# Four stacked graph layers on eight cores: inputs stored by pair, the first weights issued by ScalarE, row constants later, another form of the normalisation, and a new static order of steps

## The chip, the cores and the metric

The kernel runs on the 8 cores of one Trainium2 chip. Every core does the same work on its own 8 graphs and exchanges nothing with the others. The metric is the device time of one launch in microseconds, as the slowest core has it; the median of the runs counts.

## What is computed

64 graphs of 128 nodes with 256 features pass through four layers; `adj` is a 0/1 integer matrix per graph. Cut to what matters:

```python
# layer 0: 8 heads of 32, softmax over masked scores, 4 hops
q, k, v = x@Wq.T+bq, x@Wk.T+bk, x@Wv.T+bv
pros = softmax(where(adj == 0, -16384, q_h @ k_h.T)); z = v_h
for _ in range(4): z = 0.9 * pros @ z + 0.1 * v_h
x = layernorm(x + z)
# layer 1: one head
w = softmax(where(adj == 0, -inf, (x@Wq) @ (x@Wk).T / 16)); x = layernorm(x + (w @ (x@Wv)) @ Wo + bo)
# layer 2: 8 heads
h = softmax(where(adj == 0, -inf, q_h @ k_h.T / sqrt(32))) @ v_h; x = layernorm(x + h@Wo + bo)
# layer 3: sums over the incoming edges of each of 4 labels, then a gated unit
out = relu(concat_d(mean over adj == d of x) @ Wd.T + bd)
r, z = sigmoid(out@Wri.T + x@Wrh.T + b), sigmoid(out@Wzi.T + x@Wzh.T + b)
n = tanh(out@Wni.T + bni + r * (x@Wnh.T + bnh)); x = layernorm((1-z)*n + z*x)
```

## The kernel before

Each core treats its 8 graphs as 4 pairs, written @0 (or nothing), @1, @2, @3. Each pair has two PSUM banks of its own, A and B, and its own set of SBUF tiles. A projection is done in split precision: an operand is written as hi + lo in fp32r, and three products are summed, so a projection of a pair is 12 matmuls (`project`, L333, and `natural`, L344). Weights arrive as fp32 and are split on the chip: the step `split.j` is a copy on ScalarE (L579) and a subtraction on VectorE (L759). Group 3 (q2, k2, v2, wo2), group 4 and group 5 are 128x2048 each, group 6 is 128x1024, and groups 0 to 2 (k0, q0, v0) are 128x512.

Nothing plans at run time. Every engine walks a hand-written list, `ORDER`, of tokens `step.part@pair`; an engine takes them strictly in that order, and each step first waits on counting semaphores for what it reads (`finished(pair, engine, step)`). A step that is not ready holds everything behind it on its engine. The steps that matter below:

- x0: xT_hi copied on ScalarE (L587), xT_lo subtracted on VectorE (L785), after the load of xT
- k0, q0, v0: projections of layer 0 on TensorE; ScalarE adds the bias of k and q (L594), VectorE that of v (L807)
- s0.0 to s0.3, fill0, max0, exp0, rec0, e0, p0: scores (L367), mask (L795), row maximum (L798), exponential with row sum (L600), reciprocal (L802), scaling on GpSimd (L716), transposition (L374) and its copy to SBUF on ScalarE (L606); four parts per pair, two heads' worth each
- hop0.0 to hop0.7 and back0: attention hops (L381, copied by ScalarE, L611) and the transposition back
- absent: GpSimd turns adj into the mask (L712); xv: VectorE adds x to 0.1 v (L817), after the load of x
- y, bn, agg, eps, pow, nrm: residual sum and normalisation; pow is on GpSimd (L724), nrm on VectorE (L841); then n1, n2, n3: TensorE transposes the result (L356)
- sc, sh: the scaled and shifted copy on GpSimd (L733, L736) for the next residual
- l1w: products of layer-1 weights on TensorE (L422); rows: bo1 and bo2 are added into row constants on VectorE (L781)
- mixt, nrm3 (L964), store: the end of a pair

The normalisation is

```python
for g in range(G):
    a = nc.vector.tensor_scalar(p.y[:, g, :], p.y[:, g, :], p.mv[:, g, 0:1], p.rstd[:, g:g + 1],
                                ALU.subtract, ALU.mult)
```

All loads are issued by SyncE in the order of its list. The row constants are one load of 8 rows broadcast to 128 partitions (1 MiB) and one of 2 rows (0.25 MiB). xT, x, adj and adjT are read from arrays stored by graph, through rearranged views, so that one contiguous run in DRAM is 512 bytes (xT, adj, adjT) or 1 KiB (x).

Of the kernel before, what the change touches and what calls it, by code (L numbers as in the profile page):

```python
# [1010 lines left out]
```

## Time and profile before

| | us |
|---|---|
| median of 3 runs | 245.64 |
| lowest and highest run | 244.05 and 255.33 |
| profiled execution, span of the slowest core (core 5) | 242.2 |
| spans of the 8 cores | 238.1 to 242.2 |
| PE, DVE, ACT, POOL busy on core 5 | 216.5, 189.3, 163.4, 77.4 |

The span runs from the first to the last instruction of a core; the time of a run also holds what lies around it. No separate run time is given for the profiled execution: its span is 1.9 us under the lowest run and 3.4 us under the median. PE is TensorE (PEld its weight loads), DVE VectorE, ACT ScalarE, POOL GpSimd, SP SyncE with the queue that issues loads.

### The profile page before, as it was taken

Reading aid. Unit: us, or ns where it says so; the run is one execution under the profiler, and the core shown is the slowest. Engines: PE = TensorE matmul, PEld = TensorE weight load, DVE = VectorE, ACT = ScalarE, POOL = GpSimd, SP = SyncE. Lnnn points to the kernel's source line nnn. Section 1 sums busy time; section 2 is a strip of 40 time slices with the busy share of each in tenths; the row PEclk is TensorE's granted clock in tenths of the full one; section 3 lists DMA queues with packets and bytes.
Section 4 is the critical chain, followed back from the end, with each engine's and each line's share of the span. In section 5 each row is a group of like instructions: output and inputs, shape, how many; then the busy total and the mean of one; then the engine's idle time right before and its main releaser. Section 6 shows DMA issues by size and latency. Waiting matters only on the chain.

```text
span 242.2 us, 5654 instructions; the slowest of 8 cores (238.1 to 242.2 us)
## 1 busy us (share of the span) xinstructions
PE 216.5 (89%) x2182; PEld 191.7 (79%) x2182; DVE 189.3 (78%) x448; ACT 163.4 (67%) x526; POOL 77.4 (32%) x82
## 2 busy tenths in 40 slices
PE   7692988999889799999799898999999999999960
...
DVE  1325689799989869778798899999958467799885
ACT  3335379999979564868599898998762844542630
...
GB/s 93 289 226 251 279 318 200 0 3 3 0 4 3 0 3 3 0 5 0 0 3 1 3 0 3 0 5 0 0 3 0 3 0 0 3 1 24 55 53 43
DMA packets 8346, 11.38 MB, mean 47 GB/s; under 512 B 768, under 2 KB 6912, under 8 KB 7808
## 3 DMA queue, kind: packets, MB, share of 16 engines
...
q14 instruction: 9, 0.07, 0.1%
...
## 4 chain that ended last, share of the span: by engine, by line
PE 49%; DVE 19%; ACT 12%; SPq 7%; DMA 6%; issue 3%; POOL 3%; POOLq 0%; ACTq 0%
PE bank_A L333 12%; PE bank_B L333 8%; DMA w_in<-in_weights 6%; ACT E L600 6%; DVE y L841 4%; PE bank_A L526 4%; PE bank_A L344 4%; PE bank_B L526 4%; PE bank_A L356 3%; SPq L291 2%; DVE nmax L798 2%; PE bank_B L344 2%; DVE bank_A L795 2%; POOL E L716 2%; PE bank_B L381 2%
## 5 line engine op out<-in xcount | busy, mean ns | idle before, releaser
L716 POOL TENSOR_TENSOR E<-E,rsum 128x512 f32<-128x512 f32 x32 | 36.1, 1136 | 55.6 <-DVE rsum L802 55.5
L600 ACT ACTIVATE E<-bank_B,nmax 128x128 f32<-128x128 f32 x64 | 23.9, 459 | 0.9 <-DVE nmax L798 0.9
L600 ACT ACTIVATE E<-bank_A,nmax 128x128 f32<-128x128 f32 x64 | 23.6, 436 | 0.9 <-DVE nmax L798 0.9
L333 PE MATMUL bank_A<-xT_hi,w_hi 128*128 128x256 f32 x64 | 18.9, 314 | 2.2 <-DVE w_lo L759 2.2
L367 PE MATMUL bank_A<-kT,qT 32*128 32x128 f32 x128 | 19.8, 287 | 0.4 <-ACT E L600 0.4
L724 POOL TENSOR_TENSOR rstd<-var,minus_half 128x2 f32<-128x2 f32 x12 | 8.9, 743 | 34.8 <-DVE var L837 34.7
L367 PE MATMUL bank_B<-kT,qT 32*128 32x128 f32 x128 | 19.8, 287 | 0.0
L727 POOL TENSOR_TENSOR rstd<-var,minus_half 128x1 f32<-128x1 f32 x8 | 4.5, 564 | 46.7 <-DVE var L956 46.7
L367 PEld LDWEIGHTS bank_A<-kT,qT 32*128 32x128 f32 x128 | 15.8, 186 | 4.0 <-issue 2.4
L841 DVE TENSOR_SCALAR y<-y,mv,rstd 128x256 f32<-128x256 f32 x24 | 15.7, 695 | 3.7 <-POOL rstd L724 3.7
L333 PE MATMUL bank_A<-xT_hi,w_lo 128*128 128x256 f32 x64 | 18.1, 301 | 0.0
L600 ACT ACTIVATION_READ_ACCUMULATOR E<-bank_B,nmax 128x1 f32 x64 | 18.0, 299 | 0.0
L333 PE MATMUL bank_B<-xT_hi,w_hi 128*128 128x256 f32 x64 | 16.9, 287 | 0.0
L600 ACT ACTIVATION_READ_ACCUMULATOR E<-bank_A,nmax 128x1 f32 x64 | 16.8, 277 | 0.0
L333 PE MATMUL bank_B<-xT_hi,w_lo 128*128 128x256 f32 x64 | 16.5, 280 | 0.0
L367 PEld LDWEIGHTS bank_B<-kT,qT 32*128 32x128 f32 x128 | 15.8, 186 | 0.0
L333 PEld LDWEIGHTS bank_A<-xT_hi,w_hi 128*128 128x128 f32 x64 | 13.3, 208 | 2.6 <-DVE w_lo L759 2.5
L619 ACT ACTIVATE xT_hi<-bank_A,col 128x256 fp32r<-128x256 f32 x24 | 12.3, 569 | 3.7 <-PE bank_A L356 3.6
L333 PE MATMUL bank_A<-xT_lo,w_hi 128*128 128x256 f32 x64 | 13.7, 298 | 0.0
L344 PE MATMUL bank_A<-w_hi,xT_hi 128*128 128x256 f32 x32 | 9.5, 316 | 4.6 <-ACT kT L594 4.6
L795 DVE COPY_PREDICATED_SCALAR bank_A<-absent,fill 128x512 f32 x16 | 11.9, 743 | 2.1 <-PE bank_B L367 1.9
L759 DVE TENSOR_TENSOR w_lo<-w_in,w_hi 128x512 fp32r<-128x512 f32 (+2 forms) x7 | 11.0, 1570 | 3.2 <-ACT w_hi L579 3.2
...
## 6 DMA issues: line engine op xcount, KB each, us to landing
...
```

Source lines behind the costliest of these rows:

```text
L333: mm = nc.tensor.matmul(bank[:, oc * GN:(oc + 1) * GN], a, b, start=first and i == 0 and (last or oc == 0), stop=last and i == len(terms) ...
L344: mm = nc.tensor.matmul(bank, a, b, start=i == 0, stop=i == len(terms) - 1)
L356: mm = nc.tensor.transpose(bank[:, c * GN + g * P:c * GN + (g + 1) * P], t[:, g, c * P:(c + 1) * P], ident[:])
L367: mm = nc.tensor.matmul(bank[:, at:at + P], p.qT[hs, c, ns], p.kT[hs, c, ns], start=True, stop=True)
L526: mm = nc.tensor.matmul(p.BA[part % 2][:, :], a[:, kc, g * P:(g + 1) * P], w[:, n:n + 2, kc, :], start=kc == 0 and j == 0, stop=kc == NC - ...
L600: a = nc.scalar.activation(p.E[:, part].rearrange("p g c n -> p (g c) n")[:, k], p.AB[part % 2][:, k * P:(k + 1) * P], ACT.Exp, bias=p.nma ...
L619: a = nc.scalar.activation(to[:, c, :], p.A[:, c * GN:(c + 1) * GN], ACT.Identity, bias=colc(f"beta{L - 1}", c), scale=colc(f"gamma{L - 1} ...
L716: nc.gpsimd.tensor_tensor(e, e, p.rsum[:, part].unsqueeze(2).to_broadcast([P, SB, P]), ALU.mult).then_inc(mine, 1)
L724: nc.gpsimd.tensor_tensor(p.rstd[:], p.var[:], minus_half[:], ALU.pow).then_inc(mine, 1)
L759: nc.vector.tensor_tensor(group(w_lo, part), group(w_in, part), group(w_hi, part).bitcast(F32), ALU.subtract).then_inc(mine, 1)
L795: nc.vector.copy_predicated(s, m, f).then_inc(mine, 1)
L841: a = nc.vector.tensor_scalar(p.y[:, g, :], p.y[:, g, :], p.mv[:, g, 0:1], p.rstd[:, g:g + 1], ALU.subtract, ALU.mult)
```

## The change

Five things are changed.

1. x, xT, adj and adjT are laid out by pair on the host, with each partition's data contiguous. The two loads of xT per pair become one.
2. The weights of k0, q0 and v0 are issued by ScalarE at the very start, no longer by SyncE.
3. The load of the row constants is cut in two: bv0 alone (128 KiB broadcast) stays early; the other 7 rows and the 2 further ones come after x@1. On VectorE v0 waits for bv0 alone, and `rows` moves back in its list.
4. nrm becomes a scalar_tensor_tensor that reads rstd as a broadcast operand. The step `cols` is written with four instructions that cover what eleven did.
5. All five lists are new, and 16 matmuls on the identity stand ahead of the first projection where 22 did.

```diff
-WARM_UP = 22
+WARM_UP = 16
...
     "tensor": [
-        "k0 k0@1 q0 v0 q0@1 s0 s0.1 v0@1 l1w s0.2 s0.3 k0@2 q0@2 s0@1 s0.1@1 p0 k0@3 q0@3 p0.1 v0@2 s0.2@1 s0.3@1",
+        "k0 q0 k0@1 v0 q0@1 v0@1 s0 s0.1 s0@1 s0.1@1 l1w s0.2 s0.3 k0@2 q0@2 s0.2@1 v0@2 s0.3@1 s0@2 k0@3 p0",
+        "s0.1@2 q0@3 p0@1 v0@3 p0.1 p0.2 s0@3 p0.1@1 p0.2@1 s0.1@3 p0.3@1 p0.3 s0.2@2 s0.3@2 hop0 hop0@1 hop0.1",
...
+        "hop0@2 hop0.7 hop0.1@2 p0.1@3 back0.4@1 back0@2 back0.6 back0.5@1 back0.7 back0.1@2 p0.2@3 p0.3@3",
+        "hop0.6@1 hop0.2@2 hop0.7@1 hop0.3@2 back0.2@2 back0.6@1 hop0@3 hop0.4@2 hop0.1@3 n1 back0.3@2 back0@3",
...
     "scalar": [
-        "x0 split x0@1 split.1 split.2 k0 q0 x0@2 x0@3 k0@1 q0@1 exp0 exp0.1 l1w split.3 k0@2 exp0.2 exp0.3 q0@2",
-        "p0 exp0@1 exp0.1@1 k0@3 p0.1 split.5 p0.2 p0.3 exp0.2@1 exp0.3@1 q0@3 hop0 p0@1 p0.1@1 hop0.1 exp0@2",
-        "p0.2@1 p0.3@1 exp0.1@2 hop0@1 hop0.2 hop0.1@1 split.4 hop0.3 exp0@3 hop0.2@1 exp0.1@3 hop0.3@1 hop0.4",
-        "hop0.5 exp0.2@2 exp0.3@2 hop0.6 p0@2 hop0.7 hop0.4@1 p0.1@2 split.6 p0.2@2 p0.3@2 hop0.5@1 hop0@2",
+        "x0 split split.1 x0@1 split.2 k0 k0@1 x0@2 x0@3 q0 q0@1 exp0 exp0.1 exp0@1 l1w exp0.1@1 k0@2 split.3 q0@2",
+        "exp0.2 exp0.3 exp0.2@1 p0 k0@3 exp0.3@1 q0@3 p0@1 exp0@2 p0.1@1 p0.1 exp0.1@2 p0.2 p0.3 p0.2@1 p0.3@1",
+        "exp0@3 hop0@1 hop0 hop0.1 hop0.1@1 exp0.1@3 exp0.2@2 hop0.2 hop0.2@1 hop0.3 hop0.3@1 exp0.3@2 p0@2 hop0.4",
+        "hop0.5 exp0.2@3 p0.1@2 p0.2@2 hop0.4@1 p0.3@2 exp0.3@3 hop0.5@1 hop0@2 hop0.6 hop0.7 hop0.1@2 p0@3 p0.1@3",
+        "p0.2@3 p0.3@3 hop0.6@1 hop0.2@2 split.5 hop0@3 hop0.3@2 hop0.4@2 hop0.7@1 hop0.1@3 hi1 t1 hop0.2@3",
...
     "gpsimd": [
-        "absent absent@1 e0 absent@3 e0.1 e0.2 e0.3 e0@1 absent@2 e0.1@1 e0.2@1 e0.3@1 e0@2 e0.1@2 e0.2@2 e0.3@2",
-        "e0@3 pow e0.1@3 e0.2@3 pow@1 e0.3@3 sc e1 sc@1 sh pow.1 pow@2 e1@1 sc@2 sh@1 pow.1@1 pow@3 sc@3 e1@2",
-        "sh@2 sc.1 pow.1@2 sh@3 e2 e1@3 e2.1 e2.2 sh.1 e2.3 pow.1@3 sc.1@1 e2@1 e2.1@1 e2.2@1 e2.3@1 pow.2 sc.1@2",
+        "absent@1 absent absent@2 absent@3 e0@1 e0 e0.1 e0.2 e0.3 e0.1@1 e0.2@1 e0.3@1 e0@2 e0@3 e0.1@2 e0.2@2",
+        "e0.3@2 e0.1@3 e0.2@3 e0.3@3 pow sc pow@1 e1 pow@2 sh sc@1 sc@2 e1@1 sh@1 pow.1 sc.1 pow@3 e1@2 sc@3",
+        "pow.1@1 sh@3 sc.1@1 sh@2 pow.1@2 e2 e1@3 e2.1 e2.2 sh.1 e2.3 pow.1@3 sc.1@2 sc.1@3 e2@1 e2.1@1 e2.2@1",
+        "e2.3@1 pow.2 e2@2 e2.1@2 sh.1@1 e2.2@2 e2.3@2 pow.2@1 e2@3 sh.1@2 e2.1@3 e2.2@3 sh.1@3 e2.3@3 pow.2@2",
...
     "vector": [
-        "x0 split x0@1 split.1 split.2 v0 x0@2 fill0 max0 fill0.1 max0.1 v0@1 xv rec0 cols rec0.1 x0@3 fill0.2",
+        "x0 split split.1 x0@1 split.2 v0 x0@2 x0@3 v0@1 fill0 max0 fill0.1 max0.1 fill0@1 max0@1 fill0.1@1 xv",
+        "max0.1@1 rec0 rec0.1 rec0@1 fill0.2 max0.2 fill0.3 l1w max0.3 rec0.1@1 v0@2 fill0.2@1 rec0.2 max0.2@1",
...
     "sync": [
-        "xt w.0 xt@1 col w.1 w.2 adj row adj@1 xt@2 xt@3 l1 x x@1 adj@2 adj@3 w.3 x@2 x@3 w.4 adjt w.5 w.6 adjt@1",
+        "xt xt@1 col bv adj xt@2 xt@3 adj@1 l1 adj@2 adj@3 w.3 x x@1 row x@2 x@3 w.4 adjt w.5 w.6 adjt@1 adjt@2",
...
-                for c in range(NC):
-                    sp.dma_start(pairs[it].xT[:, c].rearrange("p (g n) -> p g n", g=G), xt_v[it][:, c]).then_inc(pairs[it].xt_loaded, 16)
+                sp.dma_start(pairs[it].xT[:], xt[it]).then_inc(pairs[it].xt_loaded, 16)
...
+                if step == "bv":
+                    sp.dma_start(row[:, 0:1], rows[0:1].unsqueeze(0).to_broadcast([P, 1, D])).then_inc(bv_loaded, 16)
...
         @block.scalar
         def _(act):
+            for j in range(3):
+                i = SLOT[GROUPS[j][0]]
+                act.dma_start(w_in[:, i:i + 1], weights[:, i:i + 1]).then_inc(w_loaded[j], 16)
...
-                        a = nc.vector.tensor_scalar(p.y[:, g, :], p.y[:, g, :], p.mv[:, g, 0:1], p.rstd[:, g:g + 1],
-                                                    ALU.subtract, ALU.mult)
+                        a = nc.vector.scalar_tensor_tensor(p.y[:, g, :], p.y[:, g, :], p.mv[:, g, 0:1],
+                                                           p.rstd[:, g:g + 1].to_broadcast([P, D]), ALU.subtract, ALU.mult)
```

## Rows read from the trace of the kernel before

**Rows 1.** Spans and mean granted clock of two of the eight cores.
```profile
core 2: 238.1 us, clock 0.979
...
core 5: 242.2 us, clock 0.971
```

**Rows 2.** The page, parts 1 and 2: busy time, and tenths in 40 slices.
```profile
PE 216.5 (89%) x2182; PEld 191.7 (79%) x2182; DVE 189.3 (78%) x448; ACT 163.4 (67%) x526; POOL 77.4 (32%) x82
...
PE   7692988999889799999799898999999999999960
...
DVE  1325689799989869778798899999958467799885
ACT  3335379999979564868599898998762844542630
```

**Rows 3.** Windows of core 5: busy us (instructions) by engine, PEclk, DMA share, GB/s.
```profile
24.00:30.00 6.00, 5.61 (x26) 4.71 (x24) 3.48 (x14) 2.54 (x16) 1.45 (x2) 0.78 0.95 274
36.00:42.00 6.00, 5.01 (x31) 5.04 (x32) 5.93 (x9) 6.00 (x34) 2.38 (x2) 0.72 0.58 219
138.00:144.00 6.00, 6.00 (x52) 5.88 (x52) 5.86 (x17) 6.00 (x32) 2.04 (x2) 1.00 0.00 0
```

**Rows 4.** Timeline of ACT, core 5: start us, us, engine line, tile [idle before].
```profile
7.16 0.63 ACT L579 ACTIVATE w_hi<-w_in 128x512 fp32r<-128x512 f32 x1 [1.59 <-DMA w_in<-in_weights]
...
21.67 0.63 ACT L587 ACTIVATE xT_hi<-xT 128x512 fp32r<-128x512 f32 x1 [2.14 <-DMA xT<-in_xt]
...
32.81 1.92 ACT L579 ACTIVATE w_hi<-w_in 128x2048 fp32r<-128x2048 f32 x1 [1.52 <-DMA w_in<-in_weights]
...
35.34 0.37 ACT L600 ACTIVATE E<-bank_A,nmax 128x128 f32<-128x128 f32 x1
...
36.70 0.39 ACT L600 ACTIVATE E<-bank_B,nmax 128x128 f32<-128x128 f32 x1
...
65.47 0.79 ACT L611 ACTIVATE zT<-bank_A 128x256 f32<-128x256 f32 x1
```

**Rows 5.** First normalisation power on POOL, timelines of core 2 and of core 5.
```profile
64.41 0.72 POOL L724 TENSOR_TENSOR rstd<-var,minus_half 128x2 f32<-128x2 f32 x1 [1.24 <-DVE var L837]
...
70.08 0.73 POOL L724 TENSOR_TENSOR rstd<-var,minus_half 128x2 f32<-128x2 f32 x1 [1.24 <-DVE var L837]
```

**Rows 6.** Timelines of SP, POOL and DVE, core 5: issue and landing of inputs.
```profile
1.73 0.46 SPq L295 DMA_DIRECT2D w_in<-in_weights  x1
...
12.43 0.86 POOL L712 TENSOR_SCALAR absent<-absent 128x256 int32<-128x256 int32 x1 [10.97 <-DMA absent<-in_adj]
17.30 0.85 POOL L712 TENSOR_SCALAR absent<-absent 128x256 int32<-128x256 int32 x1 [4.01 <-DMA absent<-in_adj]
...
27.04 0.69 DVE L817 SCALAR_TENSOR_TENSOR xn<-vnat,xn 128x512 f32<-128x512 f32 x1 [0.37 <-DMA xn<-in_x]
```

**Rows 7.** Timelines of DVE and POOL, core 5: normalisation beside a POOL operation.
```profile
94.80 0.72 DVE L841 TENSOR_SCALAR y<-y,mv,rstd 128x256 f32<-128x256 f32 x2
...
118.17 2.39 DVE L841 TENSOR_SCALAR y<-y,mv,rstd 128x256 f32<-128x256 f32 x2 [0.81 <-POOL rstd L724]
...
118.10 1.27 POOL L736 TENSOR_TENSOR xn<-xn,row 128x512 f32<-128x512 f32 x1
```

**Rows 8.** Lines L781 and L964 of DVE alone: duration ns min/median/max.
```profile
L781 DVE TENSOR_TENSOR row<-row,row_once x2: 395/828/1262, 38.4 to 38.7; 128x256 f32<-128x256 f32 x2
...
L964 DVE SCALAR_TENSOR_TENSOR xn<-xn,rstd,row x8: 475/482/484, 220.2 to 239.6; 128x256 f32<-128x256 f32 x8
```

**Rows 9.** Chain that ended last, three pieces; and PE's waits, us, times, longest.
```profile
172.82 1.42 PE bank_B L333 x12
...
174.71 0.44 PE bank_A L356 x4
...
175.62 0.57 PE bank_A L381 x16
...
PE bank_A L356 <- DVE y L841: 4.9, 5, 1.7
```

More of the change, by code:

```diff
@@ L41 @@
 SLOT = {n: i for i, n in enumerate(LOADED + ["g1", "vo1"])}
-COLS = ["bq0", "bk0", "bq2", "bk2", "bd", "bri", "brh", "bzi", "bzh", "bni", "bnh",
+COLS = ["bq0", "bk0", "bq2", "bk2", "bd", "bri", "bzi", "brh", "bzh", "bni", "bnh",
         "gamma0", "beta0", "gamma1", "beta1", "gamma2", "beta2"]
@@ L57 @@
     "tensor": [
[17 rows of a table removed]
[17 rows of a table added]
     ],
     "scalar": [
[14 rows of a table removed]
[14 rows of a table added]
     ],
     "gpsimd": [
[5 rows of a table removed]
[5 rows of a table added]
     ],
     "vector": [
[28 rows of a table removed]
[27 rows of a table added]
     ],
     "sync": [
-        "xt w.0 xt@1 col w.1 w.2 adj row adj@1 xt@2 xt@3 l1 x x@1 adj@2 adj@3 w.3 x@2 x@3 w.4 adjt w.5 w.6 adjt@1",
-        "adjt@2 adjt@3 store store.1 store@1 store.1@1 store@2 store.1@2 store@3 store.1@3",
+        "xt xt@1 col bv adj xt@2 xt@3 adj@1 l1 adj@2 adj@3 w.3 x x@1 row x@2 x@3 w.4 adjt w.5 w.6 adjt@1 adjt@2",
+        "adjt@3 store store.1 store@1 store.1@1 store@2 store.1@2 store@3 store.1@3",
     ],
@@ L252, in gnn_program @@
         l1_loaded = sem("l1_loaded")
-        col_loaded, row_loaded, row_once_loaded, stored = (sem(n) for n in ("col_loaded", "row_loaded", "row_once_loaded", "stored"))
+        col_loaded, bv_loaded, row_loaded, row_once_loaded, stored = (
+            sem(n) for n in ("col_loaded", "bv_loaded", "row_loaded", "row_once_loaded", "stored"))
         eye, cleared, consts, pre = (sem(n) for n in ("eye", "cleared", "consts", "pre"))
         row_once = over(pairs[SPARE].y, "row_once", [P, len(ROWS_ONCE), D], F32)
-        x_v = x.rearrange("(r g) n d -> r n g d", g=G)
-        xt_v = xt.rearrange("(r g) (c p) n -> r p c g n", g=G, p=P)
-        adj_v = adj.rearrange("(r g) n m -> r n g m", g=G)
-        adjt_v = adjt.rearrange("(r g) m n -> r m g n", g=G)
         out_v = out.rearrange("(r g) n d -> r n g d", g=G)
@@ L300, in _ @@
                 if step == "w":
-                    load_weights(part)
+                    i = SLOT[GROUPS[part][0]]
+                    sp.dma_start(w_in[:, i:i + len(GROUPS[part])], weights[:, i:i + len(GROUPS[part])]).then_inc(w_loaded[part], 16)
                 if step == "l1":
@@ L306, in _ @@
                     sp.dma_start(col[:], cols).then_inc(col_loaded, 16)
+                if step == "bv":
+                    sp.dma_start(row[:, 0:1], rows[0:1].unsqueeze(0).to_broadcast([P, 1, D])).then_inc(bv_loaded, 16)
                 if step == "row":
-                    sp.dma_start(row[:], rows[0:len(ROWS)].unsqueeze(0).to_broadcast([P, len(ROWS), D])).then_inc(row_loaded, 16)
+                    sp.dma_start(row[:, 1:], rows[1:len(ROWS)].unsqueeze(0).to_broadcast([P, len(ROWS) - 1, D])).then_inc(row_loaded, 16)
                     sp.dma_start(row_once[:], rows[len(ROWS):].unsqueeze(0).to_broadcast([P, len(ROWS_ONCE), D]))\
@@ L311, in _ @@
                 if step == "adj":
-                    sp.dma_start(pairs[it].absent[:], adj_v[it]).then_inc(pairs[it].adj_loaded, 16)
+                    sp.dma_start(pairs[it].absent[:], adj[it]).then_inc(pairs[it].adj_loaded, 16)
                 if step == "x":
-                    sp.dma_start(pairs[it].xn[:], x_v[it]).then_inc(pairs[it].x_loaded, 16)
+                    sp.dma_start(pairs[it].xn[:], x[it]).then_inc(pairs[it].x_loaded, 16)
                 if step == "adjt":
-                    sp.dma_start(pairs[it].adjT[:], adjt_v[it]).then_inc(pairs[it].adjt_loaded, 16)
+                    sp.dma_start(pairs[it].adjT[:], adjt[it]).then_inc(pairs[it].adjt_loaded, 16)
                 if step == "store":
@@ L585, in _ @@
                 if step == "x0":
-                    act.wait_ge(p.xt_loaded, 16 * NC)
+                    act.wait_ge(p.xt_loaded, 16)
                     nc.scalar.activation(flat(p.xT_hi), flat(p.xT), ACT.Copy).then_inc(mine, 1)
@@ L739, in _ @@
         def _(dve):
-            settled = [0]
-            def settle(ins):
-                settled[0] += 1
-                ins.then_inc(pre, 1)
-                dve.wait_ge(pre, settled[0])
             nc.vector.memset(fill0[:], -16384.0)
@@ L768, in _ @@
                     dve.wait_ge(col_loaded, 16)
-                    for n in "rz":
-                        for c in range(NC):
-                            settle(nc.vector.tensor_tensor(scolc(n, c), colc(f"b{n}i", c), colc(f"b{n}h", c), ALU.add))
-                    settle(nc.vector.tensor_scalar(scol[:, 0:2 * NC], scol[:, 0:2 * NC], 0.5, None, ALU.mult))
+                    i, h = COL["bri"], COL["brh"]
+                    nc.vector.tensor_tensor(scol[:, 0:2 * NC], col[:, i:i + 2 * NC], col[:, h:h + 2 * NC], ALU.add).then_inc(pre, 1)
                     for n, b, scale in (("nh", "bnh", 0.5), ("q2", "bq2", float(HD) ** -0.5)):
-                        for c in range(NC):
-                            a = nc.vector.tensor_scalar(scolc(n, c), colc(b, c), scale, None, ALU.mult)
-                    a.then_inc(mine, 1)
+                        nc.vector.tensor_scalar(scol[:, SCOL[n]:SCOL[n] + NC], col[:, COL[b]:COL[b] + NC], scale, None, ALU.mult)
+                    dve.wait_ge(pre, 1)
+                    nc.vector.tensor_scalar(scol[:, 0:2 * NC], scol[:, 0:2 * NC], 0.5, None, ALU.mult).then_inc(mine, 1)
                 if step == "rows":
```

19 lines of the change are left out of this document (8 added, 11 removed), and 103 rows, old and new, of the table ORDER.

## Prediction

> **What bounds the kernel now.** I read the list of cores first. Core 2 ends 4.1 us before core 5 with the same program [rows 1], so something outside the order of steps costs time on the slower cores. The page shows three stretches [rows 2]: a start with low digits on every engine (slices 1 to 6, 36 us), a stretch where ACT and DVE both stand at 8 or 9 while PE has gaps (to about 66 us), and then PE at 8 and 9 until the last two slices. PE is busy 216.5 of 242.2 us, so after the start only little can be had from order alone.
>
> The timeline of ACT tells what sets the start. ACT waits for xT of pairs 2 and 3, 2.14 us for the last, and k0@1, q0@1 and the first exponential stand behind those waits in its list. Then it waits 1.52 us for weight group 3; from that split at 32.81 us ACT runs without a gap that matters until hop0.7 at 65.47 [rows 4]. So the landing of group 3 anchors the whole first layer. The first power of the normalisation shows that this is passed on: 64.41 us on core 2, 70.08 on core 5, a lead of 5.67 us, of which 4.1 are left at the end, 0.72 of it [rows 1, 5].
>
> **Part A, the start.** Unit prices: a part of exp0 takes 1.36 us, first start to first start (35.34 to 36.70); a 128x512 copy 0.63, two in a row 1.1 [rows 4]; a projection 1.42 on PE, four transpositions 0.44, a hop 0.57 [rows 9]. Before the gapless stretch ACT had already done exp0, exp0.1 and l1w, 2 x 1.36 + 1.1 = 3.8 us. Had ACT been gapless from its first exponential, that would have started at 32.81 - 3.8 = 29.0. I call this the anchor and ask where it lies afterwards.
>
> (i) PE. w.0 is issued at 1.73 us and split at 7.16 [rows 4, 6]; ScalarE can issue it at once, about 1 us sooner, so k0 starts near 7.5 (bounds: 0 to 1.5 us gained, as three issues of 0.46 us now stand ahead of x0 on ACT; they are covered by its wait for xT). Six projections of 1.42 and some 1.3 us of lower clock lead to 17.3, two parts of scores (0.6 each, an estimate from the 0.57 of a hop) to 18.5, fill and max, two passes over 512 elements like the 0.69 of xv [rows 6], to 19.8. The six dropped warm-up matmuls only fit this earlier start and cost nothing unless w.0 is late. (ii) Mask. POOL now takes absent@1 first. adj landed at 12.43 and adj@1 at 17.30, with the 1.25 MiB of row constants between them [rows 6]. Now bv0, xT@2, xT@3 and adj@1 make 0.75 MiB, not 1.4, so adj@1 lands at 15.1 and both masks are ready at 16.8: under (i). xT@3, which q0 now stands behind on ACT, lands before adj@1 and is hidden too. (iii) The new wait. On VectorE xv stands ahead of max0.1@1 and waits for x. x was ready by about 27.0 with 4.5 MiB ahead of it and in it [rows 6]. In the new list group 3 (1 MiB) and adj@2, adj@3 go ahead of x, and the row constants behind it: 4.65 MiB, no less than before. At the rate before, x lands at 27.5; if contiguous runs let the load move at the 274 GB/s of 24 to 30 us instead of the 224 between adj and x [rows 3, 6], at 24.9. I take 26.2. Then xv and max0.1@1 end at 27.5, and exp0.1@1, due 3 x 1.36 + 1.1 = 5.2 us after the anchor, starts there. Behind xv are queued rec0 and fill0.2 too, and POOL and PE wait for them. The anchor lies at 27.5 - 5.2 = 22.3.
>
> So A is 29.0 - 22.3 = 6.7 us earlier (5.4 if x lands at 27.5, 9.2 if x is no hindrance). Group 3 itself then has 4.4 MiB in and ahead of it, not 6.0, lands near 25 to 26, and ACT wants it only 7.3 us after the anchor, at 29.6: hidden. l1 is hidden likewise. `rows` is late enough. Of 6.7 us the share 0.72 is kept: **-4.8**.
>
> The page "DMA: Bandwidth & Descriptors" of the Trainium skill, section "Issuing engines are not separate DMA queues", says that issuing from several engines saves only issue time, as all loads share the same 16 engines. By that the second queue gives no more than the 1 us in (i); the DMA share of 0.95 in the start agrees [rows 3].
>
> **Part B, GpSimd's order.** Where a POOL operation follows pow at once, nrm is late: the pair of instructions takes 2.39 us at 118.17, while POOL works from 118.10 on; undisturbed, 0.72 [rows 7]. In the new list pow is followed by sc and pow@1 by e1, which wait for later work themselves, where e0.1@3 and e0.3@3 stood. Two disturbed pairs go. PE waited for nrm 4.9 us at 5 places [rows 9], so I count 1.0 for each: **-2.0** (bounds 0 and 2 x 1.67 = 3.3). The other disturbed places keep a ready operation behind pow (pow.1@2 e2, pow.1@3 sc.1@2, pow.2@1 e2@3).
>
> **Part C, the form of nrm.** No row shows this form with these operands. The nearest undisturbed one, a scalar_tensor_tensor of 128x256 from SBUF with a scalar per partition, takes 0.482 us [rows 8]; nrm takes 0.41, 0.72 a pair [rows 7]. That is +0.07 for each of 24, 1.7 us of DVE, half of it on the path: **+0.8**. Beside POOL, the nearest row is an addition with both inputs in SBUF (L781): 395 ns and then 1262 [rows 8]. It waits as nrm does, so I take it that the new form, with two SBUF inputs, waits too. The other end is that it never waits: each of four disturbed pairs left (about 1.9 us each) falls to 0.9, **-4.0**.
>
> The page "SBUF — State Buffer" of the Trainium skill, section "Who interferes with whom", says the same against this edit: both tensor_scalar in its two-port mode and a Vector instruction with two SBUF inputs contend with a GpSimd instruction that reads SBUF. The 1262 ns agree. By that rule C gives nothing but its +0.8.
>
> **Part D, the rest of the order.** Ahead of the first n1 PE's new list holds 14 steps more: four p0 of 0.44, six hops of 0.57, four back0 of 0.22 (two transpositions), 6.1 us of work for other pairs [rows 9]. From p0 to n1 it has 2 projections, 7 parts of scores, 16 p0, 23 hops and 18 back0: 31.2 us. p0 can start at 33.5 (ahead of it on ACT, from the anchor, are 5 parts of exp0, l1w, k0@2, the split of group 3 and q0@2, 6.8 + 1.1 + 0.7 + 1.8 + 0.7 = 11.2), and with 3 us of gaps n1 comes at 68, against 72.3 before (first pow at 70.08, end of it 70.8, and the disturbed pair of nrm behind it [rows 5]). That is 4.3 sooner and 6.1 further on, 10.4. A explains 6.7, nrm's first pair 0.5; of the other 3.2 I keep 0.72: **-2.3** (bounds 0 and -3.2). The splits of groups 4, 5, 6 (1.8, 1.8, 0.95 on ACT) leave the ACT-bound stretch, for the one where PE is the bound; that is why pair 3 gets ahead. If their cover is gone there they cost 4.6. `cols` saves about 1 us of DVE while it waits anyway: nothing. The tail after the last projection is unchanged.
>
> **Sum.** -4.8 - 2.0 + 0.8 - 2.3 = -8.3. Against the profiled 242.2 this gives 233.9; the median of the runs lies 3.4 above that profile, so **237.3**.
>
> **Rivals.** (1) The new form of nrm never waits beside POOL, and D comes whole: a further 4.8 + 0.9, about 232. For it: a read alone may need less than the old form; against it: 1262 ns in L781. (2) The gain is swallowed later. For it: between 138 and 144 us DVE is busy 5.86 of 6, ACT 6.00 and PE 6.00 [rows 3], and core 2 lost 1.6 us of its lead. If x also lands late, A keeps 0.5 of 5.4, D nothing and B 1.0: -2.7 - 1.0 + 0.8 = -2.9, 242.7. (3) The change does not do what it says, the loads being no faster by contiguous runs: that is x at 27.5 and A at 3.9, 238.2, inside the forecast. (4) Slower: TensorE's clock. It was granted 0.78 at 24 to 30 us and 0.72 at 36 to 42, after PE had stood idle [rows 3]; at 1.2 GHz a projection takes twice its 1.42 us. In the new list PE reaches s0.2 with nothing left but what ACT feeds it. Work that ran before at 2.4 GHz and now at 1.2 costs its own length again, so from 8.3 us of such work on the change is a loss; 14 us, from 20 to 48 us in the main, make 251 less what is not on the path, 248. Against it: the busier lists of pairs 0 and 1 shorten the idle times.
>
> **Chances.** Forecast with rival 3 0.50 (234 to 240.5), rival 1 0.17, rival 2 0.25, rival 4 0.08. The range that leaves out 2 in 10 goes from 230.5 to 243.5; the bounds together (A -9.2, B -3.3, C -4.0, D -3.2) would reach lower, but hardly at once. About 2%, 4.9 us, is what a measurement of this kernel can tell from no change, so faster ends at 240.7: 0.50 + 0.17 + 0.4 x 0.25 = 0.77; within 2% 0.16; slower 0.07.
>
> **What would show it.** Landing of x and the start of xv at 25 to 27 us, with DVE idle ahead of it; first exponential near 20; group 3 landed before its split; first pow near 64 to 65 on the slowest core; first n1 at 68; nrm pairs of 0.9 us, two disturbed ones gone, the others still over 1.3. I am wrong if x lands by 24, if no nrm pair is longer than 1 us, if PE's clock shows more low stretches than before, or if DVE gaps appear past 100 us.

## The result, and the profile after

The changed kernel takes 238.3 us (median of 5 runs), the kernel before 246.5 (5 runs on the same chip); the ratio is 0.972, 95% interval 0.968 to 0.976. Its profiled execution has a span of 235.9 us on its slowest core against 242.2 [rows 1]. The ratios here leave disturbed executions out; of the first experiment below one execution was left, so it has no interval.

The cores of the changed kernel, and parts 1 and 2 of its page (slices of 5.9 us), answer to [rows 1, 2]:

```profile
core 0: 235.9 us, clock 0.958
...
core 2: 233.1 us, clock 0.970
```

```profile
PE 212.8 (90%) x2176; PEld 193.0 (82%) x2176; DVE 188.3 (80%) x443; ACT 162.2 (69%) x526; POOL 77.5 (33%) x82
...
PE   5699999899999789499997988999999999999951
...
DVE  0538979994899899686999999799769656858885
ACT  2654999999998465638898997897726564163530
...
PEclk9799999999999999959999997999999999999995
...
GB/s 148 185 302 325 367 312 62 3 3 4 3 3 0 3 0 6 0 0 0 4 0 3 0 3 0 1 4 0 3 0 0 3 0 0 47 1 3 44 44 44
```

The low digits of the start are gone from the third slice on. In their place there is one new hole: 4 in PE's 17th slice, 5 in the clock of the next. The start first, as ACT, DVE and POOL of core 0 show it (timeline: start, us, engine line, tile, idle before), to be read against [rows 4 to 6]:

```profile
14.72 1.15 ACT L584 ACTIVATE xT_hi<-xT 128x512 fp32r<-128x512 f32 x2
...
20.88 0.37 ACT L597 ACTIVATE E<-bank_A,nmax 128x128 f32<-128x128 f32 x1 [3.25 <-DVE nmax L786]
...
28.09 2.00 ACT L576 ACTIVATE w_hi<-w_in 128x2048 fp32r<-128x2048 f32 x1
...
24.18 0.68 DVE L805 SCALAR_TENSOR_TENSOR xn<-vnat,xn 128x512 f32<-128x512 f32 x1
...
15.22 2.23 POOL L709 TENSOR_SCALAR absent<-absent 128x256 int32<-128x256 int32 x2 [13.76 <-DMA absent<-in_adj]
...
63.27 0.73 POOL L721 TENSOR_TENSOR rstd<-var,minus_half 128x2 f32<-128x2 f32 x1 [3.73 <-DVE var L825]
```

No xT of pairs 2 and 3 is waited for, nor weight group 3, nor x (xv at 24.18 has no bracket). ACT is gapless from its first exponential at 20.88 but for 0.32 us at 60.88; that start is the anchor of the prediction (18.6 to 22.0 over the cores).

Most of what follows is read with one cut: the start of the first pow on POOL splits each core's span into a **head** and a **tail**. Mean over the 8 cores (lowest to highest), from the timelines and spans of each profiled execution:

```
kernel               head us             tail us   ratio to before (95%)
before               67.6 (64.4-70.1)    172.6     1
changed              62.9 (61.0-64.4)    171.2     0.972 (0.968-0.976)
e1 loads only        64.1 (62.5-65.6)    172.3     239.9 us, one run
e2 order only        69.2 (66.0-72.9)    169.4     0.997 (0.995-0.998)
e3 old nrm form      63.5 (62.5-64.6)    168.8     0.959 (0.955-0.963)
e4 split.4 later     62.9 (60.8-65.3)    170.3     0.968 (0.963-0.973)
e5 old layout        65.0 (64.2-66.2)    171.7     0.976 (0.971-0.981)
e6 w.0-2 by SyncE    63.0 (62.0-67.4)    170.9     0.977 (0.971-0.983)
e7 rows early        66.2 (62.3-71.8)    171.1     0.992 (0.989-0.996)
e8 e3 + pow first    62.9 (61.2-63.5)    168.7     0.958 (0.953-0.962)
e9 split.4 small     63.2 (61.0-64.1)    167.7     0.959 (0.954-0.964)
e10 before, new nrm  67.7 (64.1-70.6)    174.5     1.007 (1.002-1.013)
e11 e3 + x0 later    63.7 (63.0-64.6)    169.1     0.964 (0.960-0.969)
e12 e11 + e4         64.4 (62.7-65.8)    169.0     0.968 (0.964-0.973)
```

Of the change, 4.7 us lie in the head and 1.4 in the tail. The head varies by 1.6 to 9.5 us between the cores of an execution, since it depends on when data lands; the tail by 0.4 to 2.9. Each row is one execution; that of e7 was the slowest of its ten, those of e4 and e6 the slowest of their four.

**The new hole.** DVE, POOL and PE of core 0 from 93 us on:

```profile
94.27 2.28 DVE L749 TENSOR_TENSOR w_lo<-w_in,w_hi 128x2048 fp32r<-128x2048 f32 x1
...
98.37 1.87 DVE L829 SCALAR_TENSOR_TENSOR y<-y,mv,rstd 128x256 f32<-128x256 f32 x2 [1.82 <-POOL rstd L721]
...
94.36 3.32 POOL L730 TENSOR_TENSOR xn<-y,row 128x512 f32<-128x512 f32 x1 [0.76 <-DVE y L829]
97.64 0.69 POOL L721 TENSOR_TENSOR rstd<-var,minus_half 128x2 f32<-128x2 f32 x1
...
100.29 1.11 PE L350 MATMUL bank_A<-ident,y 128*128 128x128 f32 x4 [3.11 <-DVE y L829]
```

DVE's split.4 starts 0.09 ahead of POOL's sc@3; sc@3 takes 3.32 us where the next one takes 1.27. Behind it stands pow.1@1, behind that nrm.1@1, behind that n2@1 on PE, which waits 3.11. Then the clock falls. Windows of core 4 (busy us by engine, PEclk, DMA share, GB/s), where the same happens:

```profile
96.00:100.00 4.00, 0.88 (x8) 0.68 (x7) 2.27 (x3) 1.67 (x5) 3.25 (x4) 1.00 0.00 0
100.00:104.00 4.00, 3.96 (x28) 3.53 (x27) 3.87 (x7) 1.93 (x4) 2.63 (x2) 0.58 0.00 0
104.00:108.00 4.00, 4.00 (x22) 4.00 (x22) 2.47 (x6) 2.31 (x11) 0.00 (x0) 0.57 0.00 0
108.00:112.00 4.00, 4.00 (x42) 3.75 (x41) 3.04 (x9) 2.77 (x12) 1.71 (x2) 1.00 0.00 0
```

PE is busy 0.88 of 4 us and then works 8 us at 0.58 and 0.57, which is mostly the lower level, 1.2 GHz: it issues 22 matmuls in a window where the next one, at full clock, holds 42 (not all of the same kind).

### The profile page after: what moved, and what is told of

Its sections match the earlier page's. It is cut to its first block, busy times and chain, and to the rows that moved or that the text cites. A ratio compares the mean times of both kernels' runs of the same rounds, so it can differ in the third digit from the quotient of the medians.

```text
span 235.9 us, 5634 instructions; the slowest of 8 cores (233.1 to 235.9 us)
## 1 busy us (share of the span) xinstructions
PE 212.8 (90%) x2176; PEld 193.0 (82%) x2176; DVE 188.3 (80%) x443; ACT 162.2 (69%) x526; POOL 77.5 (33%) x82
## 4 chain that ended last, share of the span: by engine, by line
PE 49%; DVE 27%; ACT 13%; POOL 3%; issue 3%; DMA 2%; POOLq 0%; ACTq 0%; DVEq 0%
PE bank_A L327 11%; PE bank_B L327 9%; ACT E L597 7%; PE bank_B L520 5%; DVE y L829 4%; PE bank_A L520 3%; PE bank_A L375 3%; DVE nmax L786 3%; DVE xT_lo L835 3%; PE bank_B L375 3%; DMA xT<-in_xt 2%; PE bank_A L350 2%; ACT E L603 2%; DVE stats L816 2%; DVE bank_A L783 2%
## 5 line engine op out<-in xcount | busy, mean ns | idle before, releaser
L713 POOL TENSOR_TENSOR E<-E,rsum 128x512 f32<-128x512 f32 x32 | 34.5, 1088 | 39.9 <-DVE rsum L790 39.9
L327 PE MATMUL bank_A<-xT_hi,w_hi 128*128 128x256 f32 x64 | 17.7, 298 | 3.1 <-DVE w_lo L749 3.1
L327 PE MATMUL bank_B<-xT_hi,w_hi 128*128 128x256 f32 x64 | 18.4, 308 | 0.9 <-DVE xT_lo L835 0.8
L829 DVE SCALAR_TENSOR_TENSOR y<-y,mv,rstd 128x256 f32<-128x256 f32 x24 | 15.5, 684 | 3.4 <-POOL rstd L721 3.2
L327 PE MATMUL bank_A<-xT_hi,w_lo 128*128 128x256 f32 x64 | 17.2, 289 | 0.0
L597 ACT ACTIVATION_READ_ACCUMULATOR E<-bank_B,nmax 128x1 f32 x64 | 16.7, 267 | 0.0
L327 PEld LDWEIGHTS bank_B<-xT_hi,w_hi 128*128 128x128 f32 x64 | 12.8, 201 | 2.0 <-DVE xT_lo L835 1.4
L730 POOL TENSOR_TENSOR xn<-y,row 128x512 f32<-128x512 f32 x8 | 12.7, 1594 | 4.9 <-DVE y L829 4.9
L350 PE MATMUL bank_A<-ident,y 128*128 128x128 f32 x48 | 8.1, 295 | 5.8 <-DVE y L829 5.8
L327 PE MATMUL bank_B<-xT_lo,w_hi 128*128 128x256 f32 x64 | 13.2, 289 | 0.0
## 6 DMA issues: line engine op xcount, KB each, us to landing
xn<-in_x SPq DMA_DIRECT2D x4, 256.0 KB, 13.4
```

Of the source, the lines that this page charges most:

```text
L327: mm = nc.tensor.matmul(bank[:, oc * GN:(oc + 1) * GN], a, b, start=first and i == 0 and (last or oc == 0), stop=last and i == len(terms) ...
L350: mm = nc.tensor.transpose(bank[:, c * GN + g * P:c * GN + (g + 1) * P], t[:, g, c * P:(c + 1) * P], ident[:])
L597: a = nc.scalar.activation(p.E[:, part].rearrange("p g c n -> p (g c) n")[:, k], p.AB[part % 2][:, k * P:(k + 1) * P], ACT.Exp, bias=p.nma ...
L713: nc.gpsimd.tensor_tensor(e, e, p.rsum[:, part].unsqueeze(2).to_broadcast([P, SB, P]), ALU.mult).then_inc(mine, 1)
L730: nc.gpsimd.tensor_tensor(p.xn[:], p.y[:], rowc(f"gamma{part}"), ALU.mult).then_inc(mine, 1)
L829: a = nc.vector.scalar_tensor_tensor(p.y[:, g, :], p.y[:, g, :], p.mv[:, g, 0:1], p.rstd[:, g:g + 1].to_broadcast([P, D]), ALU.subtract, A ...
```

## The experiments

**e1 and e2: the two halves apart.** e1 is the changed kernel with the old compute lists, 22 warm-up matmuls and the old nrm; e2 is the kernel before with the new compute lists.

```diff
# e1, from the changed kernel
-    "tensor", "scalar", "gpsimd", "vector": [new lists]
+    "tensor", "scalar", "gpsimd", "vector": [lists of before]
-WARM_UP = 16
+WARM_UP = 22
-  scalar_tensor_tensor(... rstd.to_broadcast([P, D]) ...)
+  tensor_scalar(... rstd ...)
# e2, from the kernel before: the four compute lists alone
```

> The kernel before (its steps on TensorE, ScalarE, GpSimd and VectorE, its tensor_scalar normalisation, its 22 warm-up matmuls) with the loads of the changed kernel alone: inputs contiguous by pair, groups 0 to 2 issued by ScalarE, the v bias apart from the other row constants and these behind x, the shorter cols step. Forecast's share (part A, loads and order together, 4.8 us kept): at most 4.8 faster, near 241.5 us, ratio 0.980. Theory from the two traces (the whole gain lies ahead of the first pow and the loads are the larger half of it): 4 to 6 faster, ratio 0.975 to 0.984, x@pair 0 landed by 26, first exp near 22. Rival (the loads alone are worth nothing, since the old order brings x0 of pairs 2 and 3 late and puts the row constants' use early): 245 or more, ratio above 0.995.

> The kernel before with the new order of steps on TensorE, ScalarE, GpSimd and VectorE alone; its loads, their order on SyncE, its normalisation and warm-up stay. Forecast's shares for the order (POOL order 2.0, more work ahead of the first n1 2.3): near 242 us, ratio 0.982. Theory from the traces (all of the gain is in the head and needs the data early; behind the first pow the new order gives 1 to 1.5 and its stall at split.4 is in it): within 1 % of before, 244 to 247 us, ratio 0.990 to 1.003, with ScalarE waiting for xT of pairs 2 and 3 ahead of q0. If loads_only and order_only together give less than the whole change, the two need each other.

e1: 239.9 us and a head 3.5 shorter, tail 0.3 shorter; its theory (4 to 6 faster) is met, as far as one run can tell. e2: ratio 0.997; the tail is 3.2 shorter, where the theory had 1 to 1.5, but the head 1.6 longer. ACT of its core 3 shows why:

```profile
19.72 0.63 ACT L586 ACTIVATE xT_hi<-xT 128x512 fp32r<-128x512 f32 x1 [4.80 <-DMA xT<-in_xt]
...
22.70 0.63 ACT L586 ACTIVATE xT_hi<-xT 128x512 fp32r<-128x512 f32 x1 [2.35 <-DMA xT<-in_xt]
...
27.88 0.37 ACT L599 ACTIVATE E<-bank_A,nmax 128x128 f32<-128x128 f32 x1 [3.08 <-DVE nmax L797]
```

The new lists put x0@2 and x0@3 ahead of q0; with the old loads that is a wait of 7 us in front of everything. So the ratio was as the theory had it, by two effects of opposite sign. The lists need the loads, the loads do not need the lists, and in the tail order and loads about add (3.2 and 0.3, against 3.8 in e3). The number of warm-up matmuls and the step `cols` were not run apart.

**e3 and e10: the form of nrm**, undone in the changed kernel, and done alone in the kernel before.

```diff
# e3 (e10 is the reverse edit, from the kernel before)
-a = nc.vector.scalar_tensor_tensor(y, y, mv, rstd.to_broadcast([P, D]), subtract, mult)
+a = nc.vector.tensor_scalar(y, y, mv, rstd, subtract, mult)
```

> The changed kernel with the normalisation written as the tensor_scalar of before. Forecast (part C, the other form costs 0.8 and waits beside GpSimd all the same): 0.8 faster than the changed kernel, ratio 0.969. Theory from the traces (undisturbed pair 0.87 against 0.72, of 12 pairs a few on the path): 0 to 0.8 faster, ratio 0.969 to 0.973. Rival (the new form is what keeps it out of the port, rival 1 of the prediction): undoing it costs about 4 us, ratio 0.985 or more.

> The kernel before with the normalisation alone written in the new form, scalar_tensor_tensor with rstd broadcast. Forecast (part C): 0.8 slower, ratio 1.003. Theory from the run with the form undone (3.3 us for 12 pairs, each 0.14 longer undisturbed and 0.2 beside GpSimd, on a VectorE that is the bound): 1.5 to 3.3 slower, ratio 1.006 to 1.013. Rival 1 of the prediction (the form leaves the port, the pairs of 2.39 vanish): about 4 faster, ratio 0.984.

e3: 0.959, that is 0.0136 or 3.3 us better than the changed kernel, four times what the forecast and the theory allowed, and opposite to the rival. e10: 1.007, 1.8 us slower than before, as its theory had it. In tails, where the landing of data plays little part, the form costs 2.4 us in the new order and 1.9 in the old. The grouped line of DVE's nrm on core 2 (busy us, mean ns) of e3, then of e10; the changed kernel has 15.5 us on the same line and the kernel before 15.7 on core 2:

```profile
L829 DVE TENSOR_SCALAR y<-y,mv,rstd 128x256 f32<-128x256 f32 x24 | 13.4, 600 | 3.4 <-POOL rstd L721 3.2
```

```profile
L841 DVE SCALAR_TENSOR_TENSOR y<-y,mv,rstd 128x256 f32<-128x256 f32 x24 | 18.2, 797 | 3.7 <-POOL rstd L724 3.7
```

It adds 2.1 and 2.5 us of DVE time. Part of the two tail figures is the clock: the changed kernel has a second low stretch between 138 and 150 us on three cores (0, 1, 3) and e3 on none; the other five have tails of 170.7 and, in e3, 168.7, which leaves 2.0 for the form. In the old order the low stretch is at 114 to 126 us, on two cores before (tails 173.9 and 173.7) and on five in e10 (175.0 to 175.3); the cores without one have 172.3 and 173.6 in the mean, so 1.3 is left. A pair costs 0.87 instead of 0.73 where nothing runs beside it and 0.2 to 0.3 more where POOL does (e10 has 2.65 or 2.66 where [rows 7] has 2.39). The pairs beside POOL did not shorten: it waits as the old form does.

**e5, e6, e7: which of the load's edits counts.** Each undoes one in the changed kernel.

```diff
# e5: xt, x, adj, adjt read by graph through rearranged views, as before
# e6: SyncE's list; the three issues of ScalarE are gone
-"xt xt@1 col bv adj xt@2 ...
+"xt w.0 xt@1 col w.1 w.2 bv adj xt@2 ...
# e7: SyncE's list
-"xt xt@1 col bv adj xt@2 xt@3 adj@1 ... w.3 x x@1 row x@2 ...
+"xt xt@1 col bv adj row xt@2 xt@3 adj@1 ... w.3 x x@1 x@2 ...
```

> The changed kernel with its inputs laid out and read by graph as before (1 KB and 512-byte pieces, two transfers for each xT pair); issuer, order of the loads and everything else as changed. Theory (what shortened the head is the rate: 302 to 367 GB/s against 200 to 318, and this comes from the contiguous inputs): the rate falls back under 300, x of pair 0 lands about 3 later, the first pow comes 2 to 4 later than 63.0 (mean over the cores of the changed kernel), ratio 0.980 to 0.990. Rival (the rate comes from two issuing engines and fewer issues on SyncE, not from the layout): first pow within 1 of 63.0, ratio 0.970 to 0.975.

> The changed kernel with the weight groups 0, 1 and 2 issued by SyncE again, at the places in its order that they had before; contiguous inputs, row constants late and everything else as changed. Theory (the second issuer is the smaller half; ScalarE gets its x0 start back, 4.94 instead of 5.94, but adj lands about 1 to 2 later): first pow 0 to 2 later, ratio 0.970 to 0.979. Rival (the second issuer is what fills the DMA engines early, 148 and 185 GB/s in the first slices against 93 and 289): first pow 3 or more later, ratio 0.984 or more.

> The changed kernel with one load moved on SyncE: the row constants (10 rows broadcast to 128 partitions, 1.3 MB landed) back ahead of xT of pairs 2 and 3 and of the absent masks of pairs 1 to 3, where they stood before. Theory (they take 1.3 MB at about 330 GB/s = 4 us of the load, ahead of what ScalarE and VectorE wait for): x0@2 and x0@3 wait for their xT again, first pow 2 to 4 later, ratio 0.980 to 0.990. Rival (ScalarE is bound by its own work by then and x is not waited for): first pow within 1, ratio 0.970 to 0.975.

The place of the row constants is worth the most: ratio 0.992, above the 0.980 to 0.990 of its theory, and 5.0 us above the changed kernel, so that 0.8% of the 2.8% are left. What moved are the 9 rows without bv0, 1.1 MiB, not the 10 of the expectation. The tail is that of the changed kernel, the head is 3.3 longer in the mean and 7.4 on the last core. ACT and POOL of its core 0, and the first pow of its core 5 as the last line:

```profile
19.93 0.63 ACT L584 ACTIVATE xT_hi<-xT 128x512 fp32r<-128x512 f32 x1 [5.76 <-DMA xT<-in_xt]
...
71.77 0.73 POOL L721 TENSOR_TENSOR rstd<-var,minus_half 128x2 f32<-128x2 f32 x1 [3.74 <-DVE var L825]
...
62.34 0.73 POOL L721 TENSOR_TENSOR rstd<-var,minus_half 128x2 f32<-128x2 f32 x1 [3.73 <-DVE var L825]
```

Core 5 is not hurt at all; core 0 waits 5.76 for the xT that in the changed kernel is there at 14.72. The metric is the slowest core, so it pays more than the mean: this execution 6.9 in span, the median run the 5.0. In all ten the slowest core ends 2.8 to 5.5 us behind the mean of the eight; in the changed kernel it is 1.7 to 1.8.

The old layout costs 2.1 of head (ratio 0.976; its interval overlaps that of the changed kernel, and my range of 0.980 to 0.990 was too pessimistic). The span as the mean of eight cores tells the two apart: 236.1 to 236.8 in the four executions of e5, 234.1 to 234.7 in the changed kernel. In windows of 6 us over the first 30, the mean over all cores is 243 to 248 GB/s in the three kernels with the old layout (before, e2, e5) and 260 to 271 in the four with the new one (changed, e1, e6, e7), whoever issues; so the rate does come from the layout (e5 243, changed 263), but it is 5 to 8%, less than the slices of two slowest cores had suggested in the expectation. The first transfer is hit most: core 4 of e5 waits 4.36 for xT where the changed kernel waits 1.81 and starts at 5.22 (over the cores 2.9 to 4.4 against 1.7 to 2.8).

```profile
7.87 0.63 ACT L589 ACTIVATE xT_hi<-xT 128x512 fp32r<-128x512 f32 x1 [4.36 <-DMA xT<-in_xt]
```

The issuer is worth nothing in the mean head (63.0 against 62.9), but one core of that execution starts 4.4 us behind the mean, and the ratio is 0.977, inside its theory, though its interval overlaps that of the changed kernel. In its four executions the slowest core ends 2.1 to 4.9 us behind the mean of the eight, so a late core is no single accident here. ACT of that core 2:

```profile
11.34 0.63 ACT L573 ACTIVATE w_hi<-w_in 128x512 fp32r<-128x512 f32 x1 [6.06 <-DMA w_in<-in_weights]
```

The Trainium skill, "DMA: Bandwidth & Descriptors", section "Issuing engines are not separate DMA queues", has issuing from a second engine save only issue time. The mean head agrees; the 6.06 us of the one core are not explained by it, nor by anything else I ran: SyncE issued group 1 at 2.57 us both there and on core 0, and ScalarE's copy of it comes at 11.34 against 7.91.

**e4, e8, e9: the price of split.4.** e4 moves the step on DVE, e8 (with the old nrm form) lets pow.1@1 go ahead of sc@3 on POOL, e9 leaves out all of the subtraction but 64 columns.

```diff
# e4, vector list
-... nrm@3 eps.1@1 split.4 nrm.1@1 ... lo2@1 max2 fill2.1 y1@2
+... nrm@3 eps.1@1 nrm.1@1 ... lo2@1 max2 fill2.1 split.4 y1@2
# e8, gpsimd list, with e3's edit
-e1@2 sc@3 pow.1@1 sh@3
+e1@2 pow.1@1 sc@3 sh@3
# e9, step split on VectorE; step raw on ScalarE fills the rest
+n = 64 if part == 4 else len(GROUPS[part]) * NC * D
+nc.vector.tensor_tensor(group(w_lo, part)[:, :n], ...)
```

> The changed kernel with one step moved on VectorE: split.4 (128x2048 subtraction, 2.28 us at 94.27) from ahead of nrm.1@1 to behind the second fill of pair 0's last attention, where GpSimd and VectorE both stand idle near 106. Theory (it locked out sc on GpSimd, 3.32 us instead of 1.28, so pow.1@1, nrm.1@1 and n2@1 came 2.5 to 3 late and TensorE then ran at half clock for a stretch near 102): sc back at 1.3, pow.1@1 at 95.7, no PE wait of 3.1, the clock full from 96 to 108, 3 to 5 us faster than the changed kernel, ratio 0.952 to 0.960. Rival (the wait is absorbed later, what follows is bound by another engine): less than 1 us, ratio 0.968 to 0.973. A second one: the step collides at its new place, no gain.

> The changed kernel with tensor_scalar in the normalisation and GpSimd's pow.1@1 ahead of its sc@3 (two steps swapped). Theory (in the changed kernel sc@3 takes 3.32 beside split.4 on VectorE with pow.1@1, nrm.1@1 and n2@1 behind it; ahead of it pow.1@1 starts near 94.4 and nrm.1@1 behind split.4 at 96.5 instead of 97.9, the idle 2.7 of TensorE shrinks to about 1.3): 1 to 2 faster than the same kernel without the swap (ratio 0.9585), ratio 0.950 to 0.955. Rival (the gain is given back further down, as with the moved split.4): ratio 0.956 to 0.960.

> The changed kernel with the subtraction of split.4 on VectorE cut from 2048 columns to 64. It leaves out part of the computation: the low parts of weight group 4 are the plain weights (ScalarE copies them there in 1.75 us of its idle time near 87). Theory (between 66 and 165 VectorE is busy over 90 % and is the bound beside TensorE, so what split.4 costs is its own 2.3 on VectorE, wherever it stands there, and moving it gave only 0.4 % back): the whole 2.3 and the 2 that sc and pow.1@1 lose beside it come back, 2 to 4 faster than the changed kernel, ratio 0.955 to 0.964. Rival (TensorE's own work is the bound in this stretch and the stall costs nothing): same as the changed kernel, ratio 0.969 to 0.973.

e4 does locally all that its theory asked: on core 4 nrm.1@1 starts 33.1 us behind the first pow instead of 35.1. The whole gives 0.4%, less than the intervals can tell; that is its rival, and the theory (0.952 to 0.960) is missed. Windows of its core 4:

```profile
96.00:100.00 4.00, 2.94 (x31) 2.40 (x29) 3.72 (x6) 3.35 (x9) 3.24 (x4) 1.00 0.00 0
100.00:104.00 4.00, 3.95 (x35) 3.89 (x34) 4.00 (x7) 2.90 (x11) 1.22 (x1) 1.00 0.00 0
104.00:108.00 4.00, 2.23 (x20) 2.02 (x18) 3.67 (x9) 1.46 (x10) 0.22 (x1) 1.00 0.00 0
108.00:112.00 4.00, 2.94 (x25) 2.75 (x26) 3.49 (x6) 2.19 (x8) 1.49 (x2) 0.77 0.00 0
```

The hole of 96 to 100 us has moved to 104 to 112, and the clock's fall with it: at its new place split.4 holds up max2.1 and y1@2. (Cores 0 and 5 have a low stretch at 96 to 102 as well, 0.82 and 0.80.) e9 takes the work away and gains 3.3 us (ratio 0.959; tail 3.5 shorter), as its theory said:

```profile
100.00:104.00 4.00, 4.00 (x35) 4.00 (x36) 4.00 (x7) 2.75 (x11) 1.02 (x1) 1.00 0.00 0
104.00:108.00 4.00, 3.30 (x36) 2.97 (x35) 3.15 (x10) 2.97 (x12) 1.71 (x2) 1.00 0.00 0
108.00:112.00 4.00, 4.00 (x40) 3.86 (x41) 4.00 (x10) 3.49 (x14) 1.40 (x2) 1.00 0.01 2
```

So 2.28 us of DVE work cost 3.3 at one place and 2.3 at the other (2.6 by the tails). That DVE is about as full as PE in this part, as shown further below, would explain it; the low clock has a share too. Of e9's cores, the four with no low stretch behind 96 us until the last slices have tails of 166.5 to 166.8; core 6, with 0.88 and 0.84 between 96 and 108, has 167.5; cores 3 and 5, with a second one at 138 to 150, 169.4. e8 gave nothing (0.958 against 0.959), which is its rival, and its core 4 shows why, DVE first and then POOL:

```profile
93.82 2.28 DVE L749 TENSOR_TENSOR w_lo<-w_in,w_hi 128x2048 fp32r<-128x2048 f32 x1
96.68 2.68 DVE L829 TENSOR_SCALAR y<-y,mv,rstd 128x256 f32<-128x256 f32 x2 [0.58 <-POOL rstd L721]
...
93.97 2.67 POOL L721 TENSOR_TENSOR rstd<-var,minus_half 128x2 f32<-128x2 f32 x1 [0.62 <-DVE var L825]
96.61 1.26 POOL L730 TENSOR_TENSOR xn<-y,row 128x512 f32<-128x512 f32 x1
```

The pow itself, 0.69 otherwise, now stands 2.67 beside the subtraction, and nrm.1@1, next to sc@3, takes 2.68 instead of e3's 1.66: 1.2 earlier, 1.0 longer.

**e11 and e12: a better version?**

```diff
# e11, with e3's edit; scalar, then vector list. e12 adds e4's edit.
-x0@2 x0@3 q0 q0@1 exp0
+x0@2 q0 q0@1 x0@3 exp0
-x0@2 x0@3 v0@1 fill0 max0 fill0.1 max0.1
+x0@2 v0@1 fill0 max0 fill0.1 max0.1 x0@3
```

> The changed kernel with the tensor_scalar form, and with x0 of pair 3 moved on ScalarE from ahead of q0 to behind q0@1 and on VectorE from ahead of v0@1 to behind max0.1. Theory (ScalarE's gapless stretch starts at the first exp, which waits 3.25 for VectorE's nmax behind two xT_lo subtractions of 0.74 and two xT_hi copies; without one of each in front it starts 0.5 to 0.8 earlier and the first pow with it): 0.3 to 0.8 faster than the same kernel without the move (0.9585), ratio 0.955 to 0.957. Rival (the work is only moved, since ScalarE must do both ahead of the first pow and its wait is just filled otherwise): ratio 0.958 to 0.960.

> As the run before, and split.4 moved on VectorE behind the second fill of pair 0's last attention as well. Theory (the three edits add, the moved split.4 gave 0.4 % by itself): ratio 0.951 to 0.954, the fastest of all. Rival (with the shorter normalisation sc and pow.1@1 no longer stand in the way, and the step costs its own VectorE time in either place): same as the run before within 0.2 %.

Neither is. ACT's wait for nmax falls from 3.26 on core 4 of the changed kernel to 2.75, its first exponential comes no earlier (20.60 against 20.25), and new waits follow; core 4 of e11:

```profile
20.60 0.37 ACT L597 ACTIVATE E<-bank_A,nmax 128x128 f32<-128x128 f32 x1 [2.75 <-DVE nmax L786]
...
23.97 0.37 ACT L597 ACTIVATE E<-bank_A,nmax 128x128 f32<-128x128 f32 x1 [0.48 <-DVE nmax L786]
...
26.78 0.37 ACT L597 ACTIVATE E<-bank_B,nmax 128x128 f32<-128x128 f32 x1 [0.33 <-DVE nmax L786]
```

The mean head is 63.7 (e3: 63.5), which is the rival, and the ratio 0.964 lies above even the rival's, though not beyond its interval. e12's tail of 169.0 is e11's: moving split.4 gives nothing in this version, again the rival; that its ratio is 0.004 above e11's instead of equal comes with a head 0.7 longer, which no edit explains and the landing of data may. The fastest versions are e3 and e8, 235.1 and 234.9 us.

## Why the prediction came out right, and where it was wrong

The time (237.3 forecast, 238.3 measured) and the side are right, and the three load and order terms are near, the first of them by luck. One term was mis-sized, and one cost was not counted.

- **Part A, -4.8.** Near in size: the mean head is 4.7 shorter, the last core's 5.7 (70.1 to 64.4). But I had 6.7 at the start and kept 0.72 of it, since core 2 had lost 1.6 us of its lead on core 5. That was no share of a lead. Cores 1 and 2 alone have a low clock there, and tails of 173.9 and 173.7; the other six have 172.1 to 172.5, with heads from 66.1 to 70.1. Core 2 before:

```profile
114.00:120.00 6.00, 5.03 (x30) 4.89 (x30) 4.68 (x10) 2.63 (x8) 1.61 (x3) 0.72 0.01 3
```

In e7 seven cores with heads from 63.98 to 71.8 have tails within 0.5 us. So a start too large and a factor without ground met near the measured value. The anchor came at 20.9 on core 0 instead of 22.3, the first exponential at 20.9 instead of 20. Step (iii), the new wait for x, did not come: xv starts at 24.18, between 21.9 and 25.3 over the cores, and only one of them waited, 0.24 us. I had written that x by 24 would make me wrong; on four cores xv had started by then, as the load moved 322 GB/s between 12 and 18 us (mean of the cores), and not the 274 I took. What set the anchor was DVE's nmax, waited for 3.25. What I had nearly passed over is the largest part: the row constants went into step (ii) as a matter of adj@1's landing only, called hidden, and e7 shows 5.0 us of time on them.
- **Parts B and D, -2.0 and -2.3.** Their sum of 4.3 is to be compared with the tail: 3.2 shorter in e2, 3.8 from before to e3. No run parts the two. Six pairs of nrm were over 1.3 us before and four are now, so two are gone, as forecast. The two I named, nrm and nrm@1, are free (core 2: 1.37 and 2.39 before, 0.87 each now), and so are nrm.2 and nrm.2@1; in exchange nrm@2 and nrm.1@1 now run beside POOL, which I had not seen. Two of them, DVE of core 2:

```profile
63.51 0.87 DVE L829 SCALAR_TENSOR_TENSOR y<-y,mv,rstd 128x256 f32<-128x256 f32 x2
...
77.37 2.69 DVE L829 SCALAR_TENSOR_TENSOR y<-y,mv,rstd 128x256 f32<-128x256 f32 x2
```

The four are 2.69, 1.87, 1.65 and 1.89; at equal form the sum of all pairs fell from 15.7 to 13.4 us, 2.3. The first n1 starts at 65.2 on core 0, not 68: D did come, but most of that lead is work done early, which PE gives back only in part.
- **Part C, +0.8: the term that was mis-sized.** I took +0.07 for each instruction and half of it on the path. The 0.07 is right where nothing runs beside it (0.87 against 0.73 a pair); beside POOL it is 0.1 or more, and nearly all of it is paid: 2.4 us in the tail (2.0 at equal clock), 3.3 by the ratios. That the form waits beside POOL all the same was right, and with it rival 1 falls: 1.87 and 2.69 are still there. Here the Trainium skill, "SBUF — State Buffer", section "Who interferes with whom", counts both forms as contending with GpSimd, tensor_scalar when it is in its two-port mode, and the runs agree: nrm@2 takes 2.46 in e3 and 2.69 in the changed kernel, against 0.73 and 0.87 alone.
- **The splits, "if their cover is gone there they cost 4.6".** I costed only ACT's copies and looked at PE alone as the bound. The other half of split.4, DVE's subtraction, costs 3.3 at its new place (e9): 2.28 of its own, and a wait of PE with a fall of the clock behind it. What it cost at its old place no run shows. DVE is the second bound, as the sum over 18 windows of 6 us from 60 to 168 on core 2 of the changed kernel shows (before: PE 100.93, DVE 93.99):

```profile
sum 108.00, PE 98.33 PEld 88.23 DVE 98.33 ACT 85.61 POOL 50.75; mean PE 5.46 PEld 4.90 DVE 5.46 ACT 4.76 POOL 2.82
```

- **Rivals.** Rival 2 (gain swallowed late) was half right in kind: order won 3.8 in the tail and the new form gave 2.4 back. Rival 3 (loads no faster by the layout, 238.2) has the number nearest to the 238.3, so the time alone could not tell it from the forecast; e5 does, as the old layout moves 243 GB/s and not 263, with a head 2.1 longer. Rival 4's place was wrong: from 18 us on the start runs at full clock. The new low stretches are at 102 to 108 us (0.50 to 0.80 over the cores, 1.00 on all before) and, on cores 0, 1 and 3 only, at 144 to 150 (0.72, 0.88, 0.75, the others 1.00); these three cores lose 1.4 to 1.5 us between two nrm pairs. The clock of the eight cores is 0.969 in the mean against 0.975, so two of the signs I had named as being wrong, x by 24 and more low clock, did come without the time going wrong.
- **The sum.** -4.7 - 3.8 + 2.4 = -6.1, against 6.3 between the spans and -8.3 forecast. The forecast span of 233.9 was 2.0 too low; the time was still near by luck, since I had added 3.4 from span to median, and it is 2.4 for this kernel.

Left open: why single cores get an early transfer some us later than others of the same execution (first pow 62.3 to 71.8 in e7), and how much of e9's 3.3 is the clock.
